# Hidden product of a two-layer graph network with W1 as the stationary operand, its variance from summed squares

## What was changed

`hidden` now takes chunks of W1 as the stationary operand and streams u, so that g leaves with hidden units on partitions, already transposed, in banks 0 and 5; the eight identity matmuls of a round go. Dn can then no longer be a scalar for each partition: it is stored to DRAM, read back as a row on all partitions (`store_dn`, `spread_dn`), and VectorE multiplies uT by it (`scale_uT`) before its split; for this, A is made for graph b+2 instead of b+1. ScalarE adds b1 and applies ReLU in PSUM, copies the high half, and squares g less a shift from PSUM. GpSimd adds the four chunks of squares (`sum_squares`), TensorE sums them over partitions by two matmuls with two columns (`square_mean`), and two more columns of W2 give the mean. `q_raw` has its second product in bank 5. The lists of the engines are reordered, adj has four buffers for two, and the first and last rounds are written anew. Cut to what acts in a round:

```diff
-        ps_q = [bank[7], bank[6]]
-        ps_mean, ps_cb = bank[6][:, 0:F], bank[4][:, 0:F]
+        ps_q = [bank[6], bank[5]]
+        ps_mean, ps_cb, ps_shift = bank[6][:, 0:F], bank[6][:, 0:F], bank[6][:, F:F + 1]
...
-        def ps_w1(g):
-
-            return [bank[4], bank[2]] if g.last else [bank[5], bank[6]]
...
+        def ps_g(g):
+
+            if isinstance(g.round, int) and g.off == B - 2:
+                return [chunks(bank[0]), chunks(bank[3])]
+            return [chunks(bank[i]) for i in ((1, 2) if g.last else (0, 5))]
...
+            def store_dn(g):
+                sp.wait_ge(Dn_ready, g.count(1))
+                sp.dma_start(dn_rows[g.slot].rearrange("(c p) -> p c", p=P), Dn[g.slot4][:, :],
+                             allow_slow_non_contiguous=True).then_inc(dn_stored[g.slot], 16)
+
+            def spread_dn(g):
+                sp.wait_ge(dn_stored[g.slot], g.dn_count())
+                sp.dma_start(dn_bc[g.slot][:, :],
+                             dn_rows[g.slot].partition_broadcast(P)).then_inc(dn_spread[g.slot], 16)
...
+            def sum_squares(g):
+                pool.wait_ge(squares_ready, g.count(NC))
+                pool.tensor_tensor(pair_sum[:, :, :], squares[:, 0:2, :], squares[:, 2:4, :],
+                                   ALU.add).then_inc(pair_sum_ready, 1)
+                pool.wait_ge(pair_sum_ready, g.count(1))
+                pool.tensor_tensor(square_sum[:, :], pair_sum[:, 0, :], pair_sum[:, 1, :],
+                                   ALU.add).then_inc(square_sum_ready, 1)
...
             def step(b):
                 done, first, ahead, far = b.plus(-1), b.plus(1), b.plus(2), b.plus(3)
+                if far.exists:
+                    rstd_1(far)
+                if done.exists:
+                    rstd_3(done)
+                if ahead.exists:
+                    adj_low(ahead)
                 if done.exists:
                     q_low(done)
-                if far.exists:
-                    rstd_1(far)
-                if ahead.exists:
-                    adj_low(ahead)
                 if first.exists:
                     norm2(first)
-                if first.exists and done.exists:
+                    x1_b2(first)
                     h2_low(first)
-                if b.exists:
-                    rstd_3(b)
-                if ahead.exists:
-                    w_low(ahead)
+                sum_squares(b)
                 if first.exists:
                     y_part(first)
+                if far.exists:
+                    w_low(far)
...
-            def gT_high(g, c):
-                act.wait_ge(gT_ready, g.count(NC, c + 1))
-                act.activation(gT_hi[:, c, :, :], ps_gT[c], ACT.Copy).then_inc(gT_hi_ready, 1)
+            def relu_g(g, h):
+                act.wait_ge(w1out_ready, g.count(NC, h + 1))
+                for j in range(2):
+                    i = act.activation(ps_g(g)[h][:, j, :], ps_g(g)[h][:, j, :], ACT.Relu,
+                                       bias=b1_s[:, 2 * h + j:2 * h + j + 1])
+                i.then_inc(relu_ready, 1)
+
+            def gT_high(g, h):
+                act.wait_ge(relu_ready, g.count(NC, h + 1))
+                act.activation(gT_hi[:, 2 * h:2 * h + 2, :], ps_g(g)[h], ACT.Copy).then_inc(gT_hi_ready, 1)
+
+            def squares_3(g, h):
+                act.wait_ge(gT_lo_ready, g.count(NC, h + 1))
+                act.activation(squares[:, 2 * h:2 * h + 2, :], ps_g(g)[h], ACT.Square,
+                               bias=neg_shift[:, 0:1]).then_inc(squares_ready, 1)
+
+            def shift_squares(g):
+                for c in range(NC):
+                    act.wait_ge(q_ready, g.count(NC, c + 1))
+                    i = act.activation(shift_sq[:, c:c + 1], ps_q[c][:, F:F + 1], ACT.Square,
+                                       bias=neg_shift[:, 0:1])
+                i.then_inc(shift_sq_ready, 1)
...
-            def relu_g(g_, c):
-                act.wait_ge(conv1_ready, g_.count(NC, c + 1))
-                act.activation(g[:, c, :], g[:, c, :], ACT.Relu, accum_out=gsum[:, c:c + 1]).then_inc(g_ready, 1)
...
-            def mean_3(g):
-                act.wait_ge(g_ready, g.count(NC))
-                act.activation(nmean3[:, :], gsum[:, :], ACT.Copy,
-                               scale=-(HID ** -1.5)).then_inc(nmean3_ready, 1)
...
-            def squares_3(g_):
-                act.wait_ge(nmean3_ready, g_.count(1))
-                for c in range(NC):
-                    i = act.activation(squares[:, c, :], g[:, c, :], ACT.Square, scale=HID ** -0.5,
-                                       bias=nmean3[:, c:c + 1], accum_out=var3[:, c:c + 1])
-                i.then_inc(var3_ready, 1)
...
             def step(b):
...
+                done, first, ahead, far = b.plus(-1), b.plus(1), b.plus(2), b.plus(3)
+                if done.exists:
+                    shift_squares(done)
+                if ahead.exists:
+                    hT_high(ahead)
+                    B_low(ahead)
+                uT_high(b)
+                if ahead.exists:
+                    A_high(ahead, 0)
+                    A_high(ahead, 1)
+                    adj_high(ahead)
                 if done.exists:
                     for c in range(NC):
                         q_high(done, c)
-                elif b.exists:
-                    w2_high()
-                if ahead.exists and done.exists:
-                    hT_high(ahead)
-                if first.exists:
-                    A_high(first, 0)
-                if ahead.exists:
-                    adj_high(ahead)
-                if b.exists:
-                    for c in range(NC):
-                        relu_g(b, c)
-                if b.exists:
-                    gT_high(b, 0)
-                if first.exists:
-                    A_high(first, 1)
-                if b.exists:
-                    gT_high(b, 1)
-                    mean_3(b)
-                if first.exists:
-                    h_2(first)
                 if ahead.exists:
                     V_high(ahead, 0)
                     Q_copy(ahead, 0)
+                for h in range(2):
+                    relu_g(b, h)
+                    gT_high(b, h)
+                squares_3(b, 0)
                 if first.exists:
+                    h_2(first)
                     h2_high(first)
+                squares_3(b, 1)
                 if ahead.exists:
-                    Be_high(ahead)
                     V_high(ahead, 1)
                     Q_copy(ahead, 1)
-                if b.exists:
-                    squares_3(b)
-                if ahead.exists:
-                    B_high(ahead)
+                if far.exists:
+                    Be_high(far)
+                    B_high(far)
...
-            def conv1(g_, c):
-                dve.wait_ge(w1out_ready, g_.count(NC, c + 1))
-                dve.scalar_tensor_tensor(out=g[:, c, :], in0=ps_w1(g_)[c][:, :], scalar=Dn[g_.slot4][:, c:c + 1],
-                                         in1=b1_bc[:, :], op0=ALU.mult, op1=ALU.add).then_inc(conv1_ready, 1)
+            def scale_uT(g):
+                dve.wait_ge(uT_ready, g.count(1))
+                if not g.plus(-1).exists:
+                    dve.wait_ge(dn_row_ready, 1)
+                else:
+                    dve.wait_ge(dn_spread[g.slot], g.dn_count())
+                dve.tensor_tensor(ps_uT(g)[:, :, :], ps_uT(g)[:, :, :],
+                                  dn_bc[g.slot][:, :].unsqueeze(1).to_broadcast([P, NC, N]),
+                                  ALU.mult).then_inc(uT_scaled, 1)
...
+            def var_3(g):
+                dve.wait_ge(square_mean_ready, g.count(1))
+                dve.wait_ge(shift_sq_ready, g.count(1))
+                for c in range(NC):
+                    i = dve.tensor_scalar(var3[:, c:c + 1], ps_q[c][:, F + 2:F + 3], shift_sq[:, c:c + 1], 0.0,
+                                          ALU.subtract, ALU.max)
+                i.then_inc(var3_ready, 1)
...
-                done, first, ahead, next_ = b.plus(-1), b.plus(1), b.plus(2), b.plus(4)
+                done, first, ahead, far, next_ = b.plus(-1), b.plus(1), b.plus(2), b.plus(3), b.plus(4)
+                if next_.exists:
+                    stats_1(next_)
                 if ahead.exists:
-                    centre_xT(ahead)
-                if b.exists:
-                    uT_low(b)
+                    Be_low(ahead)
+                    hT_low(ahead)
+                scale_uT(b)
+                if next_.exists:
+                    aggr_1(next_)
+                if done.exists:
+                    var_3(done)
                 if first.exists:
-                    degrees(first)
+                    degree(first, 0)
+                uT_low(b)
+                if first.exists:
+                    degree(first, 1)
+                    deg_rec(first)
+                    aggregate(first)
                 if done.exists:
```

(222 more changed lines are left out.)

479 lines of the change are left out of this document (273 added, 206 removed).

## The computation

```python
def hypergraph_conv(x, adj, W, b):
    H = (adj != 0)
    w = adj.reshape(N, -1)[:, :C]                 # the first row of adj
    xw = einsum('ncd,hd->nch', x, W)
    Dn = 1 / einsum('nce,ne->nc', H, w)           # 0 where the sum is 0
    Be = 1 / H.sum(axis=1)
    m = Be[:, :, None] * einsum('nce,nch->neh', H, xw)
    return Dn[:, :, None] * einsum('nce,neh->nch', H, m) + b

h = relu(layernorm(x));  x = x + relu(concat(h, (adj @ h) / deg) @ W.T)
h = relu(layernorm(x))
g = relu(hypergraph_conv(h, adj, W1, b1))         # 256 -> 512
g = layer_norm(g, gamma, beta)                    # mean and variance over the 512
x = x + h + hypergraph_conv(g, adj, W2, b2)  # 512 -> 256; h is the inner residual
```

## Baseline

| | |
|---|---|
| Time, median of 3 (lowest to highest) | 496.75 us (495.53 to 496.88) |
| The profiled execution: its own time, its span | 496.4 us, 494.3 us |
| TensorE (PE) busy, matmuls | 481.2 us (97%), 3264 |
| TensorE weight loads (PEld) busy | 443.6 us (90%) |
| VectorE (DVE) busy | 426.1 us (86%) |
| ScalarE (ACT) busy | 382.0 us (77%) |
| GpSimd (POOL) busy | 323.1 us (65%) |
| Chain of waits that ended last | PE 90%; DVE 3%; POOL 2%; ACT 2%; issue 1%; DMA 1% |
| DMA | 39.75 MB, mean 80 GB/s |
| Granted TensorE clock, mean | 0.996 of full speed |

### Profiler output for the unedited kernel

The page is one execution under the profiler, slowest core; times in us unless marked ns, Lnnn a source line. Parts: engine busy times, 40 slices in busy tenths (PEclk is TensorE's granted clock), DMA queues, the critical chain, the costliest instruction groups (busy, mean ns, idle before and its releaser), DMA issues.

```text
span 494.3 us, 10978 instructions
## 1 busy us (share of the span) xinstructions
PE 481.2 (97%) x3264; PEld 443.6 (90%) x3264; DVE 426.1 (86%) x1326; ACT 382.0 (77%) x992; POOL 323.1 (65%) x506
## 2 busy tenths in 40 slices
PE   6989999999999999999999999999999999999986
PEld 5778999999999999999999999999999999999975
DVE  4787889888889988888988888898888899888875
ACT  2677787788878778888777887877888787788762
POOL 3685666676666677666667666666766667777533
PEclk9899999999999999999999999999999999999999
DMA  8342554535454445344354445534444536532001
GB/s 268 114 76 28 95 94 77 75 69 88 82 90 79 91 68 73 76 92 93 78 76 76 80 86 87 85 82 73 74 85 80 91 89 83 68 63 43 23 23 42
DMA packets 48725, 39.75 MB, mean 80 GB/s; under 512 B 10816, under 2 KB 48064, under 8 KB 48704
## 3 DMA queue, kind: packets, MB, share of 16 engines
q1 hardware_dynamic: 48704, 39.50, 43.7%
HBM read 31.07 MB, written 8.42 MB: 80 GB/s over the span
## 4 chain that ended last, share of the span: by engine, by line
PE 90%; DVE 3%; POOL 2%; ACT 2%; issue 1%; DMA 1%; SPq 0%; DVEq 0%; POOLq 0%; ACTq 0%
PE bank L1048 79%; PE bank L1147 5%; PE bank L1113 3%; PE bank L1107 3%; DMA WabT_raw<-WabT 1%; POOL W_lo L347 1%; POOL W2c L342 1%; DVE hT_lo L726 0%; ACT h L551 0%; ACT W2g L490 0%; DVE g L706 0%; ACT g L535 0%; DVE h_lo L691 0%; DVE gT_lo L691 0%; POOL y L405 0%
## 5 line engine op out<-in xcount | busy, mean ns | idle before, releaser
L377 POOL TENSOR_TENSOR h_lo<-h,h_hi 128x512 fp32r<-128x512 f32 x29 | 37.6, 1296 | 70.9 <-ACT h_hi L557 70.9
L1048 PE MATMUL bank<-W_hi,gT_hi 128*128 128x256 f32 x256 | 72.5, 283 | 1.1 <-DVE gT_lo L691 1.0
L1048 PE MATMUL bank<-W_lo,gT_hi 128*128 128x256 f32 x256 | 72.4, 283 | 0.0
L1048 PE MATMUL bank<-W_hi,gT_lo 128*128 128x256 f32 x256 | 72.4, 283 | 0.0
L535 ACT ACTIVATE g<-g 128x512 f32<-128x512 f32 x64 | 40.5, 632 | 23.5 <-DVE g L706 20.7
L519 ACT ACTIVATE gT_hi<-bank 128x512 fp32r<-128x512 f32 x64 | 38.4, 601 | 25.7 <-PE bank L1147 25.7
L1048 PE MATMUL bank<-Wab_hi,hT_hi 128*128 128x512 f32 x128 | 53.6, 419 | 2.6 <-DVE hT_lo L726 2.6
L706 DVE SCALAR_TENSOR_TENSOR g<-bank,Dn,b_bc 128x512 f32<-128x512 f32 x64 | 48.1, 751 | 6.1 <-PE bank L1048 3.3
L691 DVE TENSOR_TENSOR uT_lo<-bank,uT_hi 128x512 fp32r<-128x512 f32 x32 | 22.1, 691 | 35.2 <-ACT uT_hi L523 35.2
L1048 PEld LDWEIGHTS bank<-W_hi,gT_hi 128*128 128x128 f32 x256 | 49.0, 191 | 3.2 <-issue 1.9
L1048 PE MATMUL bank<-Wab_lo,hT_hi 128*128 128x512 f32 x128 | 51.2, 400 | 0.0
(11 more groups left out here) (133 smaller groups left out, 1759.5 us busy)
## 6 DMA issues: line engine op xcount, KB each, us to landing
x_s<-x SPq DMA_DIRECT2D x32, 256.0 KB
xT_s<-xT SPq DMA_DIRECT2D x32, 256.0 KB
adjT_s<-adjT SPq DMA_DIRECT2D x32, 256.0 KB
out<-y SPq DMA_DIRECT2D x31, 256.0 KB, 2.2
mean_bc<-mean_rows SPq DMA_DIRECT2D x29, 128.0 KB, 4.9
WabT_raw<-WabT SPq DMA_DIRECT2D x2, 256.0 KB, 5.3
W2T_raw<-W2T SPq DMA_DIRECT2D x1, 512.0 KB, 5.5
W1T_raw<-W1T SPq DMA_DIRECT2D x1, 512.0 KB, 6.4
```

The costliest lines, as they stand in the source:

```text
L377: pool.tensor_tensor(h2_lo[:, :, :], h2[:, :, :], h2_hi[:, :, :].bitcast(F32), ALU.subtract).then_inc(h2_lo_ready, 1)
L1048: i = pe.matmul(out_[:, 0:rhs.shape[-1]], lhsT, rhs, start=n == 0, stop=n == len(pairs) - 1)
```

## Timing with the edit

Run time went up by 40.5%.

The change makes the kernel slower: 696.09 us (median of 4, 695.35 to 700.42) against 496.14 us, a ratio of 1.4055 (95% interval 1.3985 to 1.4124). The forecast was 527 us, between 508 and 546.

A forecast was written before the change was run, and what follows sets the result against it. The prediction took TensorE to set the time, at some 14.5 us a round before the change. Net +1.1 us a round times 29 rounds gave +32 us, less 2 for first and last rounds: 527 us, between 508 and 546.

The forecast's parts named there:

- The change removes 0.79 us and adds two matmuls, about 0.2 us: On TensorE, eight transposes (0.79 us) go and two matmuls with two columns come, saving about 0.6 us a round, 18 us.
- `q_raw` (the product with W2) waits for both squares, so TensorE stands 1.7 us a round: On TensorE, bank 5 is released after 4.5 us with 2.84 us of work to fill it, leaving about 1.7 us standing.
- The ScalarE side of the sum: Six ScalarE steps from the end of `hidden` to the second squares, which release bank 5: about 4.5 us.
- Net +1.1 us a round: Each round gets 1.1 us longer from TensorE's standing less the saved products; times 29 rounds, +32 us.
- Without the stall only the removed transposes count, about 480 us: Strongest opposite case: ScalarE's steps overlap so that bank 5 is free when `q_raw` arrives; about 480 us.
- keeps its columns: On TensorE, the hidden product itself has as many columns after the change as before.
- The shorter first and last rounds give back 2: The first and last rounds get shorter, taking 2 us off the +32 us.
- Slower, 0.87: Chance given to the whole kernel becoming slower: 0.87, against 0.10 for faster and 0.03 for the same.

## Looking back

### Why the prediction was wrong

**The main cause.** The change takes 200 us more mainly because each round stores Dn, 1 KB as 256 pieces of 4 bytes, on the queue that also carries the store of y. With this store alone (its spread left out) the kernel took 710.59 us; with the spread alone 519.34 us; with neither 515.02 us; as changed 696.09 us. Behind the store of Dn the store of y lands 8.0 us after its issue, without it 2.6 us. GpSimd may not write the next y into that buffer before that (151.3 us of waiting), and behind this in its list stand the low half of w (`w_low`), for which TensorE waits 120.0 us, and the reciprocal deviation (`rstd_3`), for which VectorE waits 135.1 us. That the small pieces make this store slow was not tried apart: no run stored the same 1 KB in fewer pieces.

The kernel before has a store of the same shape in each round, that of the means, and its store of y landed in 2.2 us. There SyncE's list puts the store of y behind the spread of the means, and SyncE issues that spread only when the store of the means has landed:

```profile
SPq L252 <- DMA mean_rows<-mv: 157.8, 29, 7.4
```

So in the rounds the store of y never stood behind an unfinished one. After the change it follows the store of Dn by 4.8 us in the round from 308.21 us on, with no wait for that store between.

The Trainium skill, page "DMA: Bandwidth & Descriptors", section "Queues, rings and completion order", says that a transfer's semaphore increment lands only after every earlier write of the same DMA engine. The late landing (8.0 against 2.6 us) agrees with that but does not test it, because here the bytes of y, xT and adj themselves moved late: 4 GB/s from 310 to 312 us with 768 KB queued. By the section "Specifications" of the same page of the Trainium skill, pieces under 512 B are done as a read, a change and a write back; no run here shows that step by itself. What inside the DMA engines holds the later transfers was not tried.

**The round, summed.** A round without the Dn transfers and with four buffers for y takes 14.51 us. In the round of the change from one store of y (308.21 us) to the next (328.84 us), TensorE's second half of A begins 3.78 us after the first where 0.24 us is the distance at speed: 3.5 us. The granted clock was 0.50 (1.2 GHz, the lower of the two levels) from 317.33 to about 322.6 us of work. What that costs is read from the same products at both levels: the six of 512 columns take 2.56 us there (318.78 to 321.34) and 1.41 us at the higher level (305.59 to 307.00). By that ratio the 5.3 us would have been 2.9 us: an estimate of 2.4 us. 14.5 + 3.5 + 2.4 = 20.4 us; from store to store it is 20.63 us, and 0.2 us are left over. The clock had fallen while TensorE stood from 313.9 us on, and rose again some 5 us after work resumed. So the wait cost about 1.7 times its own length.

**Step by step.**

- "The change removes 0.79 us and adds two matmuls, about 0.2 us": the step that failed. It left out what the change adds on the DMA queue and so put the store of Dn and its spread at nothing; without these two the kernel took 515.02 us, so that they are worth some 181 of the 200 us. And the two matmuls with two columns cost 0.42 us, the distance from the first of them to the next product; the trace has them as four instructions:

```profile
311.61 0.56 PE L1210 MATMUL bank<-per_hidden,square_sum 128*128 128x2 f32 x4
312.03 0.37 PE L1155 MATMUL bank<-V_hi,adj_hi 128*128 128x258 f32 x1
```

- "`q_raw` (the product with W2) waits for both squares, so TensorE stands 1.7 us a round": wrong by a misplaced wait. It stands ahead of the second of the two W2 products, not the first, so that TensorE has 2.84 + 1.42 = 4.26 us of work to fill. The ScalarE side of the sum was right: 4.5 us were forecast; the last squares end 4.2 us after the second ReLU starts, which follows the end of `hidden`. The timeline of ScalarE after the change, from that ReLU to those squares:

```profile
304.38 0.81 ACT L584 ACTIVATE bank<-bank,b_s 128x256 f32<-128x256 f32 x2
305.22 0.60 ACT L590 ACTIVATE gT_hi<-bank 128x512 fp32r<-128x512 f32 x1
305.71 0.68 ACT L594 ACTIVATE squares<-bank,neg_shift 128x512 f32<-128x512 f32 x1
306.28 1.09 ACT L630 ACTIVATE h<-x,nmr,rstd 128x256 f32<-128x256 f32 x2
307.40 0.63 ACT L636 ACTIVATE h_hi<-h 128x512 fp32r<-128x512 f32 x1
307.94 0.67 ACT L594 ACTIVATE squares<-bank,neg_shift 128x512 f32<-128x512 f32 x1
```

  What is left is TensorE's wait for the squares, 7.1 us over 26 rounds, 0.27 us each.
- "Net +1.1 us a round": 6.3 us was measured, from 14.53 to 20.84 us as means over 21 and 14 rounds.
- "Without the stall only the removed transposes count, about 480 us": with the Dn transfers out and four buffers for y the kernel took 507.26 us, its rounds 14.51 us as before. The 0.79 us of the transposes went into 0.42 us for the sums of squares, 0.27 us of waiting and 0.09 us in the hidden product, which "keeps its columns" but takes 2.83 us as 24 matmuls of 256 columns (247.73 to 250.56 in that run) where it took 2.74 us as twelve of 512 (249.85 to 252.59 before).
- "The shorter first and last rounds give back 2" (us): they cost about 13 us, as the same run shows, since its rounds are as long as before and the kernel before took 494.35 us on that chip.
- "Slower, 0.87": right by luck. The stall that was to make it slower is 0.27 us a round, less than the transposes gave back; the store that did make it slower is not in the forecast.

**A reading that misled.** The table of waits names `w_low` for TensorE's 120 us and the store of y for GpSimd's 151 us. Moving `w_low` ahead in GpSimd's list did not help (725.36 us, TensorE then waits 123.0 us for q). Four buffers for y in place of two removed GpSimd's wait and still gave 661.82 us, since SyncE then waited for the store of Dn before the load of x. (Both ran where the kernel before took 542.71 us.) Each wait was a place where the slow store surfaced, and only taking out the store brought the rounds near their old length.

### What to carry to other kernels

A transfer that turns a column into a row through DRAM, 4 bytes to a piece, was priced here by what stood behind it in the queue and by the buffers that those transfers release, not by its bytes. Before a change that adds a transfer in each round, follow the loop that it may close: from issue to landing, to the instruction that waits for the buffer, to what stands behind that in the same list. When waits merely move from one place to the next as they are removed, take out the suspected source rather than the next wait.

### What was not expected of the hardware

A store of 1 KB in 256 pieces held up 768 KB behind it for about 5 us after the issue of the store of y, with the DMA engines at a share of 0.01 in two of those microseconds. In the run with four buffers for y, on the chip where the kernel before took 542.71 us, one such store took 17.4 us from issue to landing.
